# Slot lists: the third part of the edge weight is multiplied into the key one-hot on GpSimd instead of VectorE

**Trace summary.** The page is one execution under the profiler, slowest core; times in us unless marked ns, Lnnn a source line. Parts: engine busy times, 40 slices in busy tenths (PEclk is TensorE's granted clock), DMA queues, the critical chain, the costliest instruction groups (busy, mean ns, idle before and its releaser), DMA issues. The chain is left out here.

```text
span 12344.5 us, 167937 instructions
## 1 busy us (share of the span) xinstructions
PE 6260.2 (51%) x60710; PEld 5230.7 (42%) x60711; DVE 5180.6 (42%) x8155; ACT 1574.7 (13%) x4592; POOL 4833.7 (39%) x5701
## 2 busy tenths in 40 slices
PE   4666689962332333323323332686998344444444
PEld 3333389941222222212222222586998233333333
DVE  7888878840111111111111111697887322222223
ACT  3666500020000000000000000131000010111011
POOL 2111100016656655456566556001000455555564
PEclk7777799985565566655555555556999666666666
DMA  1000042231111111111111111474222122222222
GB/s 40 0 0 0 13 91 82 83 134 46 54 53 45 54 53 53 46 56 42 40 45 42 41 40 44 172 291 146 92 92 75 53 55 65 59 55 59 59 60 57
DMA packets 322867, 798.45 MB, mean 65 GB/s; under 512 B 157570, under 2 KB 196012, under 8 KB 303436
## 3 DMA queue, kind: packets, MB, share of 16 engines
q1 hardware_dynamic: 147804, 423.30, 10.3%
q0 software_dynamic: 153216, 312.49, 9.8%
q10 hardware_dynamic: 21744, 61.34, 1.2%
HBM read 714.98 MB, written 81.79 MB: 65 GB/s over the span
## 5 line engine op out<-in xcount | busy, mean ns | idle before, releaser
L1013 POOL DMA_INDIRECT ggnn_edges_G<-trans_d,ggnn_edges_rid x3136 | 2962.4, 945 | 2144.5 <-DVE ggnn_edges_rid L1031 1212.9
L1143 PE MATMUL ggnn_edges_PS<-ggnn_edges_OH,ggnn_edges_G 128*128 128x128 f32 x6272 | 1230.3, 338 | 2841.5 <-issue 2339.4
L1143 PEld LDWEIGHTS ggnn_edges_PS<-ggnn_edges_OH,ggnn_edges_G 128*128 128x128 f32 x6272 | 1082.6, 248 | 2992.2 <-issue 2899.6
L1013 POOL DMA_INDIRECT mpnn_edges_G<-msg_d,mpnn_edges_rid x1568 | 1479.3, 943 | 1254.2 <-DVE mpnn_edges_rid L1031 791.0
L1085 DVE TENSOR_TENSOR acc<-acc,ggnn_edges_PS 128x128 f32 x224 | 64.1, 286 | 3540.9 <-remote 2139.0
L1143 PE MATMUL mpnn_edges_PS<-mpnn_edges_OH,mpnn_edges_G 128*128 128x128 f32 x3136 | 594.1, 331 | 677.1 <-issue 473.9
L632 ACT ACTIVATE prep_OJF<-prep_OJ,prep_fld 128x98 bf16<-128x98 bf16 x3136 | 849.0, 362 | 553.2 <-DVE prep_OJ L688 553.2
L1143 PEld LDWEIGHTS mpnn_edges_PS<-mpnn_edges_OH,mpnn_edges_G 128*128 128x128 f32 x3136 | 533.1, 238 | 781.5 <-issue 580.9
L1119 PE MATMUL mpnn_edges_PS<-wt_late,mpnn_edges_at 128*128 128x256 f32 x1568 | 546.2, 471 | 626.4 <-issue 433.6
L838 PE MATMUL prep_PS<-prep_OJF,prep_OHr 128*128 128x490 bf16 x1582 | 581.6, 550 | 214.2 <-DVE prep_OHr L717 214.2
L1119 PEld LDWEIGHTS mpnn_edges_PS<-wt_late,mpnn_edges_at 128*128 128x128 f32 x1568 | 350.9, 242 | 713.9 <-issue 476.2
(11 more groups left out here) (440 smaller groups left out, 10058.2 us busy)
## 6 DMA issues: line engine op xcount, KB each, us to landing
ba_rows<-slot_d SPq DMA_DIRECT2D x49, 3136.0 KB
HB<-slot_d SPq DMA_DIRECT2D x49, 1568.0 KB
heads_rows<-slot_d SPq DMA_DIRECT2D x49, 1568.0 KB
ggnn_edges_G<-trans_d,ggnn_edges_rid POOLq DMA_INDIRECT x3136
mpnn_edges_at<-in_edge_attr SPq DMA_DIRECT2D x112, 448.0 KB
trans_d<-gcn_edges_tb ACTq DMA_DIRECT2D x49, 512.0 KB
trans_d<-ggnn_edges_tb ACTq DMA_DIRECT2D x49, 512.0 KB
mpnn_edges_G<-msg_d,mpnn_edges_rid POOLq DMA_INDIRECT x1568
```

The source lines that it names most:

```text
L1013: pool.indirect_dma_start(G[:, s, c, :], None, table, bass.IndirectOffsetOnAxis(ap=rid[:, s, c:c + 1].bitcast(U32), axis=0)).then_inc(gath ...
L1143: mm = pe.matmul(wp[s % 2], G[:, s, c, :], OH[:, s % 2, c, :], start=c == 0, stop=c == GC - 1)
```

**Old kernel.**

| what | value |
|---|---|
| median of 3 runs | 12352.76 us (12346.27 to 12372.68) |
| profiled execution: time, span | 12346.29 us, 12344.5 us |
| busy in the span: TensorE / VectorE / ScalarE / GpSimd | 6260.2 / 5180.6 / 1574.7 / 4833.7 us |
| the loop over slots | from about 130 to 1515 us of the span |

**Task.**

```python
edge_index = jnp.stack([src, dst])
x = _layernorm(x + _L0_gnn_ref(x, edge_index, edge_weight, W, b), axis=-1)   # then three more layers

def _L0_gnn_ref(x, edge_index, edge_weight, W, b):
    ...
    deg = jax.ops.segment_sum(w_f, dst_f, num_segments=N)
    deg_inv_sqrt = jnp.where(deg > 0, jax.lax.rsqrt(deg), 0.0)
    norm = deg_inv_sqrt[src_f] * w_f * deg_inv_sqrt[dst_f]
    h = x @ W
    msgs = h[src_f] * norm[:, None]
    out = jax.ops.segment_sum(msgs, dst_f, num_segments=N)
    return out + b
```

**Change tried.** GpSimd multiplies the key one-hot of slot k with the third part of the weight, after it has posted the small tiles of that slot and once the one-hot is there. A new semaphore, `third`, tells VectorE (before it overwrites the one-hot's buffer two slots later), TensorE (before it places the slot) and GpSimd itself that this is done. VectorE multiplies two parts instead of three.

```diff
+            third, = sems("prep", "third")
...
                     n = pool.value_load(turns_to[0:1, NCH:NCH + 1], min_val=1, max_val=KCAP // SL)
+                    pool.sem_inc(third, 2)
                     with pool.Fori(0, n) as i:
...
                             pool.wait_ge(wdone, k + 1)
+                            pool.wait_ge(third, k + 1)
                             pool.wait_ge(product, k + 1)
...
                             pool.wait_ge(posted, k + 1)
+                            pool.wait_ge(hot_key, k + 3)
+                            pool.wait_ge(place_ready, k + 1)
                             passed(pool, tick)
+                            nc.gpsimd.tensor_tensor(out=OJF[:, par, :, 4, :].rearrange("p c (h a) -> p c h a", a=2),
+                                                    in0=OJ[:, par].rearrange("p c (h a) -> p c h a", a=2),
+                                                    in1=w2[:, par, 2].unsqueeze(2).to_broadcast([P, GC, BK // 2, 2]),
+                                                    op=ALU.mult).then_inc(third, 1)
...
                         dve.wait_ge(scaled, k + 1)
                         dve.wait_ge(wdone, k + 1)
+                        dve.wait_ge(third, k + 1)
                         V.tensor_tensor(out=halves(OJ[:, par]), in0=pairs(key2[:], BK), in1=same_rows(iob[:, 0:BK], BK),
                                         op=ALU.is_equal).then_inc(hot_key, 1)
...
-                        for a in range(3):
+                        for a in range(2):
                             ins = V.tensor_tensor(out=halves(OJF[:, par, :, 2 + a, :]), in0=halves(OJ[:, par]),
                                                   in1=pairs(w2[:, par, a], BK), op=ALU.mult)
                         ins.then_inc(wdone, 1)
...
                         pe.wait_ge(wdone, k + 3)
+                        pe.wait_ge(third, k + 3)
                         pe.wait_ge(place_free, k + 2)
```

**Estimate beforehand.** The prediction took VectorE to bound the slot loop, busy 1204.61 of 1385 us. Losing 2.6 us and saving 0.81 us costs 1.8 us per slot, 200 us over 112 slots, giving 12555 us, range 12410 to 12720.

**Effect.** Change in run time: +1.5%.

The kernel became slower: 12536.29 us (12527.35 to 12552.86) where the kernel before took 12349.98 us in the same comparison, a ratio of 1.0151 with a 95% interval of 1.014 to 1.0161, or 186 us.

A forecast was written before the change was run, and what follows sets the result against it.

The forecast's parts named there:

- VectorE bounds the loop, and one multiplication less is worth 0.81 us per slot, 91 us: Slot loop: VectorE busy 1204.61 of 1385 us; one of three weighing operations removed saves 0.81 us per slot, 91 us.
- GpSimd needs about 2.6 us for the operation: GpSimd's new two-input multiplication on 128x1372 elements: 2.6 us, estimated by elements from 2961 ns for 1568.
- the forecast's worry that the broadcast weight would make it slower than that: GpSimd's multiplication: broadcast inputs slower than assumed would make the loss larger; no size given.
- The two engines exclude each other, and the second twin operation is the one held: After the key one-hot: GpSimd slips in behind VectorE's first twin operation and holds up the second for its whole length.
- The whole 2.6 us are lost: 291 us: Each slot: VectorE loses 2.6 us at the second twin operation and saves 0.81 us, net 1.8 us.
- If GpSimd gets its turn one operation later, the loss is smaller: Slot loop: about 1.2 us hides behind a reduction and two PSUM reads; loss 0.6 us per slot, 70 us; no chance given.
- Nothing else in the loop was given a price: Slot loop: the forecast counted only the hold of 2.6 us and the saving of 0.81 us per slot.
- The forecast's strongest way to the other side: Slot loop: GpSimd's long operation does not hold VectorE; 91 us gained, time 12262 us; faster was given 0.14.

**Why the prediction was right.**

The forecast was a loss of about 200 us, by a collision on one named operation; measured were 186. The main cause is that collision: GpSimd's multiplication reads SBUF and takes 2.48 us, and VectorE's second twin operation (a multiplication of 196 elements per partition, second after the key one-hot that releases GpSimd), which has both inputs in SBUF, waits for its end, 2487 ns on average where it took 368, or 237 us over 112 slots. VectorE is the engine that bounds the loop, and its saving from one multiplication less is only 87 us.

- **VectorE bounds the loop, and one multiplication less is worth 0.81 us per slot, 91 us.** It held, a little smaller: 0.78 us, 87 us. With the third weight part left out on both engines the kernel ran at 0.9931 of the time before (interval 0.9908 to 0.9954) and its loop was 67 us shorter, so most of the saving is real as long as GpSimd does not multiply.
- **GpSimd needs about 2.6 us for the operation.** It was 2.48 us, 1.81 ns per element against the 1.89 ns of the float32 operation that the estimate came from; the forecast's worry that the broadcast weight would make it slower than that did not come true.
- **The two engines exclude each other, and the second twin operation is the one held.** Shown, in 106 of 112 slots. With one of its operands moved to PSUM the twin multiplication took 0.36 us beside the same 2.48 us on GpSimd, the wait moved to the next operation with two SBUF inputs (1.52 us for 0.87), and the ratio to the kernel before fell from 1.0151 to 1.0023. With a memset of 2.52 us, which reads nothing, in place of the multiplication, neither of the two was held (0.36 and 0.87 us), and the ratio was 0.9949. The Trainium skill (SBUF — State Buffer, "Who interferes with whom") says that a VectorE instruction with two SBUF inputs contends with a GpSimd instruction that reads SBUF and not with one that only writes it; this case agrees: 2.60 us beside the multiplication, 0.36 us beside the memset.
- **The whole 2.6 us are lost: 291 us.** This term was too large. The twin multiplication lost 2.24 us in a usual slot (2606 - 364 ns, the medians) and 2.12 us on average, 237 us: GpSimd's operation was 0.12 us shorter than estimated, it starts 0.10 us ahead of the twin operation, and of the twin operation's own 0.36 us only 0.22 follow GpSimd's end. In six slots GpSimd, waiting for TensorE, came later and did not hold it (least time 361 ns).
- **If GpSimd gets its turn one operation later, the loss is smaller.** This rival of the forecast is what happened in those six slots: the twin operation ran first and the product was held instead, 1.82 to 1.98 us for 0.87, some 1 us where the rival's figures make 1.4 (2.6 less 1.2 hidden). The start that decides between the two, 0.10 us ahead of the twin operation or 0.01 us behind it, was closer than the forecast could know; that the usual slot fell on the dear side was in part luck.
- **Nothing else in the loop was given a price.** With the size of the hold, this was the step that missed. The product in the six slots and the operation after it, which met GpSimd's small copies more often, took 10 us more, and 25 us of idle time came in, 20 of them ahead of the first operation of each turn of four slots: 1.9 us there on average instead of 1.16. That idle time was 51.4 us in all with two multiplications in VectorE's loop and 31.2 us with three, whether VectorE waited on the new semaphore or not: VectorE's sequencer takes 4.07 us for the branch and six register loads there, whatever the engine does meanwhile. The terms left out, 35 us, and the saving that was 4 us too large make up for most of the hold that was 54 us too large, which is why the sum came out 14 us from the measured difference. That it came so close is luck; the mechanism is not.

The forecast's strongest way to the other side, that a long operation on GpSimd would not hold VectorE at all, fell with the trace after: 2.60 us for 196 elements.

**What to carry to other kernels.**

Before work goes from VectorE to GpSimd, look at which VectorE operations run just after the event that releases it: here both operations with two SBUF inputs that met GpSimd's multiplication, the twin operation and the product, waited until it was over, while a reduction, two reads from PSUM and the twin operation with one operand in PSUM ran on beside it. So 0.78 us saved were paid with 2.2 us per slot, although GpSimd was idle four fifths of the loop; its idle time was worth only what lay beside operations of another kind. Which operation is hit can hang on 0.1 us: the hold was 2.24 us where GpSimd started just ahead of the twin operation and about 1 us, on the product, where it started just behind it. Putting one operand of the held operation in PSUM takes most of the price away (1.0151 became 1.0023), but by itself left no gain, as the next operation of that kind waited (1.52 us for 0.87).

**What the runs showed of the hardware that was not expected.**

- The idle time of VectorE at the top of a turn was 31.2 us in 27 turns with three multiplications per slot and 51.4 us with two, in every traced run, down to the tenth of a microsecond: taking twelve multiplications of a turn down to eight gave back 0.75 us of the 3.1 us that it saved. The engine's sequencer needs 4.07 us from the loop's branch to the last of six register loads, and it starts on them as the last weighing of the turn begins; the operations beside them take 3.44 us with three multiplications and 2.66 us with two. Either way the next turn's first operation starts 4.6 us after that weighing, so the multiplication saved there only made VectorE wait longer.
- In these traces the engine that started first kept its pace. Where GpSimd's multiplication started 0.10 us ahead, VectorE's operation took 2.60 us for 0.36; where it started 0.01 us behind (one of five such slots), VectorE's kept its 0.36 us and GpSimd's took 2.69 us for 2.48.
- The operation that waits for the other engine shows the wait as its own duration, on VectorE (2.60 us for 0.36) as on GpSimd (a copy of 28 elements had 0.88 us beside the product and 0.21 us alone). No view of waits names this one: VectorE's busy time rose while it did less.
